# One selective-scan layer: VectorE's chunk loop written out, cw made by ScalarE, a reordered chunk and a split last chunk

**Profiler page.** How to read it: one execution, slowest core, us unless ns; L and a number is a source line. 1 busy time by engine, 2 the same in 40 slices (tenths; PEclk the granted TensorE clock), 3 DMA queues, 4 the chain that set the end, 5 groups by cost and what they waited for, 6 DMA issues and landing times.

```text
span 696.2 us, 17194 instructions
## 1 busy us (share of the span) xinstructions
PE 642.3 (92%) x4465; PEld 424.0 (61%) x4465; DVE 655.2 (94%) x2113; ACT 542.7 (78%) x1345; POOL 119.3 (17%) x229
## 2 busy tenths in 40 slices
PE   8799999999999999999999999999999999987965
PEld 6667666666665666666566666656666665643532
DVE  5557999999999999999999999999999999999993
ACT  4577888987878798787879878787988878887550
POOL 0112133111111121111112111111211111132100
PEclk9989999999999999999999999999999999999795
DMA  5489986767787666778867677786667778667500
GB/s 142 138 215 231 232 211 172 208 169 185 188 211 198 176 183 173 181 188 211 205 169 185 172 180 191 208 207 175 182 167 183 193 203 218 166 163 179 144 8 8
DMA packets 75051, 123.93 MB, mean 178 GB/s; under 512 B 8544, under 2 KB 21112, under 8 KB 75016
## 3 DMA queue, kind: packets, MB, share of 16 engines
q1 hardware_dynamic: 75024, 123.62, 69.0%
HBM read 110.97 MB, written 12.58 MB: 177 GB/s over the span
## 4 chain that ended last, share of the span: by engine, by line
DVE 66%; issue 22%; PE 2%; ACT 2%; DVEq 0%; POOL 0%; ACTq 0%; POOLq 0%
DVE pre L571 43%; DVE h L579 22%; DVE yg L587 1%; PE pv L458 1%; ACT xv L759 1%; PE py L425 0%; PE pv L455 0%; ACT zx L730 0%; ACT xnT L711 0%; PE pv L445 0%; PE pv L380 0%; ACT xh L704 0%; DVEq L651 0%; ACT ygT L771 0%; PE pv L363 0%
## 5 line engine op out<-in xcount | busy, mean ns | idle before, releaser
L571 DVE SCALAR_TENSOR_TENSOR pre<-h,ad,xv 128x256 f32<-128x256 f32 x768 | 338.1, 480 | 11.1 <-ACT xv L759 10.9
L759 ACT ACTIVATE xv<-xv,bc 128x512 f32<-128x512 f32 x384 | 272.9, 747 | 0.0
L579 DVE TENSOR_SCALAR h<-pre 128x256 f32<-128x256 f32 x1024 | 254.7, 290 | 0.1
L425 PE MATMUL py<-h,cw 128*32 128x512 f32 x1024 | 138.2, 612 | 23.7 <-DVE h L579 23.6
L347 PEld LDWEIGHTS pc<-diag,xr 128*128 128x128 f32 x1024 | 122.6, 193 | 26.7 <-issue 25.1
L347 PE MATMUL pc<-diag,xr 128*128 128x128 f32 x1024 | 134.1, 280 | 1.4 <-ACT xr L670 1.2
L571 DVE SCALAR_TENSOR_TENSOR pre<-h,ad,pv 128x256 f32<-128x256 f32 x256 | 110.8, 473 | 5.7 <-issue 3.2
L730 ACT ACTIVATE zx<-pv,cols 128x48 f32<-128x48 f32 x248 | 52.5, 364 | 62.8 <-PE pv L380 62.8
L923 POOL TENSOR_SCALAR ad<-th,acol 128x16 f32<-128x16 f32 x32 | 18.6, 581 | 348.0 <-ACT th L741 338.7
L336 PEld LDWEIGHTS pg<-xt,win 128*128 128x128 f32 x512 | 59.7, 191 | 23.2 <-issue 22.5
L336 PE MATMUL pg<-xt,win 128*128 128x128 f32 x512 | 65.3, 281 | 0.5 <-ACT sg L765 0.5
(11 more groups left out here) (81 smaller groups left out, 658.0 us busy)
## 6 DMA issues: line engine op xcount, KB each, us to landing
xv<-xn_scratch SPq DMA_DIRECT2D x384, 256.0 KB, 4.8
xn_scratch<-xn SPq DMA_DIRECT2D x32, 256.0 KB, 2.1
xt<-in_xT SPq DMA_DIRECT2D x32, 128.0 KB, 2.1
xtb<-in_xT SPq DMA_DIRECT2D x32, 128.0 KB, 2.1
out<-fin SPq DMA_DIRECT2D x32, 128.0 KB, 1.7
win<-in_w_in SPq DMA_DIRECT2D x2, 512.0 KB, 5.1
wout<-in_w_out SPq DMA_DIRECT2D x1, 512.0 KB, 6.5
rows<-in_rows SPq DMA_DIRECT2D x1, 100.0 KB
```

The costliest lines, as they stand in the source:

```text
L425: mm = pe.matmul(py[k % 2][32 * q:32 * q + 32, :], c_of[:, 128 * r + 32 * q:128 * r + 32 * q + 32], h[:, (4 * r + q) % 8, :], start=False, ...
L571: dve.scalar_tensor_tensor(out=pre[:, half], in0=h[:, (s - 1) % 8, half], scalar=ad[k % 2][:, s:s + 1], in1=v[:, half], op0=ALU.mult, op1= ...
L579: dve.tensor_scalar(h[:, s % 8, half], pre[:, half], -CLIP, CLIP, ALU.max, ALU.min).then_inc(s_h[e], 1)
L759: act.activation(xv[j][:, n, :], xv[j][:, n, :], ACT.Copy, scale=bc[j][:, 0, s:s + 1]).then_inc(s_v, 1)
```

**Old kernel.**

- time, median of 3 runs: 697.72 us (696.37 to 698.58)
- the profiled execution: time, span: 698.05 us, 696.2 us
- VectorE (DVE) busy: 655.2 us (94%), 2113 instructions
- TensorE (PE) busy; its weight loads: 642.3 us (92%); 424.0 us (61%)
- ScalarE (ACT) busy: 542.7 us (78%)
- GpSimd (POOL) busy: 119.3 us (17%)
- granted TensorE clock, mean: 0.974 of full speed

**Computes.**

```python
xr, gate = split(x @ W_in.T, 2);  xr = xr + cond[:, None, :]          # x (8, 512, 256), inner width 512
xc = silu(causal depthwise conv, 4 taps, of xr, + b_conv)
xn = layernorm(xc) * ln_g + ln_b
Bm, Cm, dt = split(xn @ W_xproj.T, 3);  dt = tanh(dt @ W_dt.T + b_dt) * 0.01      # 16 states
Ad = 1 - dt * tanh(A_log);  Bd = Bm * min(norm(xn), 1)
h = clip(h * Ad[t] + Bd[t] (outer) xn[t], -10, 10);  y[t] = Cm[t] . h              # 512 steps in order
out = x + ((y + D * xn) * silu(gate)) @ W_out.T
```

**Modification.**

- VectorE's program for all 32 chunks is written out instead of looping over chunks 4 to 27.
- GpSimd's `spread_rows`, which made cw from the spread coefficients, is gone. TensorE transposes that third of zx instead of multiplying it by tsel, and ScalarE copies the result from PSUM into cw; the step products now wait for it too.
- TensorE's, ScalarE's and GpSimd's work within a chunk has another order from the second chunk on; how many chunks ahead each piece is done is the same.
- In the last chunk TensorE has filler products and adds the residual ahead of the last y group; the gating, the turn and the output projection behind it are in two halves.

```diff
--- before.py
+++ after.py
@@ -129,7 +129,7 @@
         zx = sb("zx", [128, 3, NS, NB])
         w0 = sb("w0", [128, NS * NB])
         th = sb("th", [128, T])
-        bc = [sb(f"bc{j}", [128, 2, T]) for j in range(2)]
+        bc = [sb(f"bc{j}", [128, T]) for j in range(2)]
         ad = [sb(f"ad{j}", [128, T]) for j in range(2)]
         cw = [sb(f"cw{j}", [128, 4, 136]) for j in range(2)]
 
@@ -148,7 +148,7 @@
         py = [psum(f"py{j}") for j in range(2)]
         pc = psum("pc")
         pg = psum("pg")
-        Z, BLK, OUT = slice(0, 48), 64, slice(0, 256)
+        Z, BLK, TURNED, OUT = slice(0, 48), 64, slice(128, 256), slice(0, 256)
 
         s_first = sem("s_first")
         s_win = sem("s_win")
@@ -382,9 +382,10 @@
 
             def row_coef(i, k):
                 pe.wait_ge(s_zx, num(i, k, 1, 1))
-                for n in range(3):
-                    mm = pe.matmul(pv[1][:, BLK + T * n:BLK + T * n + T], zx[:, n, :, :].rearrange("p s b -> p (s b)"),
-                                   tsel, start=True, stop=True)
+                for n, kind in enumerate((0, 2)):
+                    pe.matmul(pv[1][:, BLK + T * n:BLK + T * n + T], zx[:, kind, :, :].rearrange("p s b -> p (s b)"),
+                              tsel, start=True, stop=True)
+                mm = pe.transpose(pv[1][:, TURNED], zx[:, 1, :, :].rearrange("p s b -> p (s b)"), ident[:, :])
                 mm.then_inc(s_blk, 1)
 
             def step_products(i, k, waits_xn=True):
@@ -392,6 +393,7 @@
                 pe.wait_ge(s_w0, num(i, k, 1, 1))
                 pe.wait_ge(s_xn, num(i, k, 1, 1))
                 pe.wait_ge(s_bc, num(i, k, 1, 1))
+                pe.wait_ge(s_cw, num(i, k, 1, 1))
                 if waits_xn:
                     pe.wait_ge(s_xn, num(i, k, 1, 2))
                 if from_chunk(i, k, 2):
@@ -437,56 +439,81 @@
                     mm = pe.matmul(pg[:, :], xtb[k % 2][:, kt, :], win[:, kt, DI:], start=(kt == 0), stop=(kt == KT - 1))
                 mm.then_inc(s_gate, 1)
 
-            def turn_y(i, k, last=False):
+            def turn_y(i, k):
                 pe.wait_ge(s_ygs, num(i, k, 1, 1))
-                if not last:
-                    pe.wait_ge(s_pre[1], num(i, k, T, T + 3))
+                pe.wait_ge(s_pre[1], num(i, k, T, T + 3))
                 for m in range(MT):
                     mm = pe.transpose(pv[2][:, 128 * m:128 * m + 128], yg[:, 128 * m:128 * m + 128], ident[:, :])
                 mm.then_inc(s_yt, 1)
 
-            def project_out(i, k, last=False):
-                pe.wait_ge(s_yts, num(i, k, 1, 1))
+            def residual(i, k):
+
                 if from_chunk(i, k, 1):
                     pe.wait_ge(s_fin, num(i, k))
-                if not last:
-                    pe.wait_ge(s_pre[1], num(i, k, T, T + 4))
                 for kt in range(KT):
                     pe.matmul(pv[3][:, OUT][:, 128 * kt:128 * kt + 128], xtb[k % 2][:, kt, :], ident[:, :],
                               start=(kt == 0), stop=False)
+
+            def project_out(i, k):
+                pe.wait_ge(s_yts, num(i, k, 1, 1))
+                pe.wait_ge(s_pre[1], num(i, k, T, T + 4))
+                residual(i, k)
                 for m in range(MT):
                     mm = pe.matmul(pv[3][:, OUT], ygT[:, m, :], wout[:, m, :], start=False, stop=(m == MT - 1))
                 mm.then_inc(s_o, 1)
 
+            def filler(bank, n):
+
+                for j in range(n):
+                    pe.matmul(bank[:, :], diag[:, 0, 0, :], win[:, 0, 0:DI], start=True, stop=True)
+
+            def last_turn(i, k, e):
+
+                pe.wait_ge(s_ygs, num(i, k, 1, e + 1))
+                for m in range(2 * e, 2 * e + 2):
+                    mm = pe.transpose(pv[2 - 2 * e][:, 128 * m:128 * m + 128], yg[:, 128 * m:128 * m + 128], ident[:, :])
+                mm.then_inc(s_yt, 1)
+
+            def last_out(i, k, e):
+
+                pe.wait_ge(s_yts, num(i, k, 1, e + 1))
+                for m in range(2 * e, 2 * e + 2):
+                    mm = pe.matmul(pv[3][:, OUT], ygT[:, m, :], wout[:, m, :], start=False, stop=(m == MT - 1))
+                if e == 1:
+                    mm.then_inc(s_o, 1)
+
             def window(i, k, c):
                 if c >= 1:
                     y_group(i, k - 1, 3)
+                skip(i, k)
+                if c + 1 < NCH:
+                    token_coef(i, k + 1)
                 if c + 2 < NCH:
                     turn_xhat(i, k + 2, pv[0])
-                if c + 1 < NCH:
-                    token_coef(i, k + 1)
-                skip(i, k)
                 if c + 3 < NCH:
                     conv(i, k + 3, 0)
                 if c >= 1:
                     turn_y(i, k - 1)
+                if c + 3 < NCH:
+                    conv(i, k + 3, 1)
                 y_group(i, k, 0)
-                if c + 1 < NCH:
-                    row_coef(i, k + 1)
                 if c + 2 < NCH:
                     turn_back(i, k + 2, pv[0])
                 if c + 3 < NCH:
-                    conv(i, k + 3, 1)
+                    conv(i, k + 3, 2)
                 if c >= 1:
                     project_out(i, k - 1)
+                if c + 3 < NCH:
+                    conv(i, k + 3, 3)
                 y_group(i, k, 1)
-                if c + 3 < NCH:
-                    conv(i, k + 3, 2)
-                    conv(i, k + 3, 3)
+                if c + 1 < NCH:
+                    row_coef(i, k + 1)
                 gate(i, k, min(4, NCH - c))
-                y_group(i, k, 2)
                 if c + 1 < NCH:
                     step_products(i, k + 1, c + 2 < NCH)
+                if c == NCH - 1:
+                    filler(pc, 2)
+                y_group(i, k, 2)
                 if c + 4 < NCH:
                     project(i, k + 4)
 
@@ -551,9 +578,13 @@
                 pair(i)
             pair(14, 14)
             pair(15, 15)
+            residual(15, 1)
+            filler(pc, 3)
             y_group(15, 1, 3)
-            turn_y(15, 1, last=True)
-            project_out(15, 1, last=True)
+            for e in range(2):
+                last_turn(15, 1, e)
+            for e in range(2):
+                last_out(15, 1, e)
 
 
         @block.vector
@@ -646,13 +677,14 @@
             dve.wait_ge(s_zx, 1)
             dve.tensor_scalar(w0[:, :], zx[:, 0, :, :].rearrange("p s b -> p (s b)"), round0, None, ALU.mult).then_inc(s_w0, 1)
             dve.wait_ge(s_zero, 3)
-            pair(0, 0)
-            pair(1, 1)
-            with dve.Fori(MAIN.start, MAIN.stop) as i:
-                pair(i)
-            pair(14, 14)
-            pair(15, 15)
-            gated(15, 1)
+            for i in range(NCH // 2):
+                pair(i, i)
+            dve.wait_ge(s_sg, NCH)
+            dve.wait_ge(s_yt, NCH - 1)
+            dve.wait_ge(s_yg, 4 * NCH)
+            for e in range(2):
+                half = slice(256 * e, 256 * e + 256)
+                dve.tensor_tensor(yg[:, half], py[1][:, half], sg[:, half], ALU.mult).then_inc(s_ygs, 1)
 
 
         @block.scalar
@@ -736,11 +768,13 @@
                 if from_chunk(i, k, 1):
                     act.wait_ge(s_ad, num(i, k))
                 if from_chunk(i, k, 2):
-                    act.wait_ge(s_cw, num(i, k, 1, -1))
                     act.wait_ge(s_v, num(i, k, COPIED, -COPIED))
-                act.activation(th[:, :], pv[1][:, BLK + 2 * T:BLK + 3 * T], ACT.Tanh, bias=bdt).then_inc(s_th, 1)
-                act.activation(bc[k % 2][:, :, :].rearrange("p n t -> p (n t)"), pv[1][:, BLK:BLK + 2 * T], ACT.Copy
-                               ).then_inc(s_bc, 1)
+                act.activation(th[:, :], pv[1][:, BLK + T:BLK + 2 * T], ACT.Tanh, bias=bdt).then_inc(s_th, 1)
+                act.activation(bc[k % 2][:, :], pv[1][:, BLK:BLK + T], ACT.Copy).then_inc(s_bc, 1)
+                if from_chunk(i, k, 2):
+                    act.wait_ge(s_yg, num(i, k, 4, -4))
+                act.activation(cw[k % 2][:, :, 0:128].rearrange("p r (q n) -> p r q n", q=4)[:, :, :, 0:NB],
+                               pv[1][:, TURNED].rearrange("p (q r n) -> p r q n", q=4, r=4), ACT.Copy).then_inc(s_cw, 1)
 
             def round_weights(i, k):
 
@@ -756,7 +790,7 @@
                 if n == 0:
                     act.wait_ge(s_bc, num(i, k, 1, 1))
                 act.wait_ge(s_xv[j][n], turn(i, k, 16, 16))
-                act.activation(xv[j][:, n, :], xv[j][:, n, :], ACT.Copy, scale=bc[j][:, 0, s:s + 1]).then_inc(s_v, 1)
+                act.activation(xv[j][:, n, :], xv[j][:, n, :], ACT.Copy, scale=bc[j][:, s:s + 1]).then_inc(s_v, 1)
 
             def gate_silu(i, k):
                 act.wait_ge(s_gate, num(i, k, 1, 1))
@@ -777,41 +811,44 @@
                 act.activation(fin[k % 2][:, :], pv[3][:, OUT], ACT.Copy).then_inc(s_fin, 1)
 
             def steps(i, k, c):
+                if c >= 1:
+                    scale_v(i, k, 5)
+                    scale_v(i, k, 6)
+                if c + 3 < NCH:
```

(71 more changed lines are left out.)

**Estimate beforehand.** VectorE alone was taken to set the pace, with everything else hidden behind it. From 697.7 us came off 8.4 (loop), 5 (cw), 1 (head) and 4.5 (tail): 678.8 us, range 674.5 to 686.

**Outcome.** New time over old: 0.9697, so faster.

The changed kernel took 676.15 us (median of 4 runs, 675.45 to 677.45), the kernel before beside it 697.42 us (median of 4, 696.37 to 698.58). The ratio is 0.9697, with a 95% interval of 0.9674 to 0.972: 21.3 us, or 3%, faster. The profiled executions have spans of 674.9 us and 696.2 us.

A forecast was written before the change was run, and what follows sets the result against it.

The forecast's parts named there:

- The loop: VectorE's hardware loop: two chunks take 40.56 us against 39.86 in straight-line code; twelve passes give back 8.4 us.
- GpSimd's write of cw: In every chunk it lengthens a VectorE instruction group; moving it to ScalarE saves 0.16 us each, 5 us over 30 chunks.
- The head: Chunk 1: scaling steps 5 to 10 earlier gains about 1.5 us; ScalarE's extra copy in first chunks costs about 0.5 us.
- The tail: Last y group and projection: fillers shorten the former from 1.93 to 1.07 us; with halves and early residual, 4.5 us gained.
- The way to no gain: Step coefficients leave ScalarE later; step products 1 us late in each of 30 chunks would give 709 us; slower given 0.03.

**Why the prediction was right, and which term was too small.**

The forecast was a faster kernel, 678.8 us in a range of 674.5 to 686; 676.15 us were measured. The parts below are read from VectorE's starts in the traces and not from the medians: these mix in the head, where TensorE's granted clock differs from execution to execution by some 2 us of the total.

**Main cause.** VectorE's scan is a chain of instructions without slack, so the kernel became faster by what each of its chunks became shorter. Of 21.3 us, 8 came from writing out its loop: with the loop alone put back the kernel took 683.69 us, 7.5 us more, and VectorE's stretch from the first to the last gating grew by 8.0 us. Another 5.1 to 5.8 us came from taking one small instruction per chunk off GpSimd: with cw, the weights of the y products, alone made there again the kernel took 680.19 us, 4.0 us more with a faster head, that stretch grew by 5.1 us, and each chunk took 19.89 instead of 19.72 us.

**The loop: said 8.4 us, measured 8.0 and 8.3.** The step compared two chunks of straight-line code with two of the loop in one trace of the kernel before (39.86 and 40.56 us). It held, and the same edit made alone in the kernel before gave 8.3 us by VectorE's stretch (688.07 us in all). The price of 0.70 us for two chunks was right partly by luck. GpSimd's write fell under a clip pair in the loop (0.23 us lost) and under a `pre` pair outside (0.17 us), so some 0.1 us of it was not the loop's, and one of the two chunks outside took 19.97 us instead of 19.89, since the way into the loop costs 0.08 us; the two nearly cancel, and 0.69 us were measured. Also, 12 passes have 11 turns, and the waits at the first two turns were 0.34 and 0.31 us, not 0.29 as the longest. About half of the 8.0 us lies in the turns, 11 of 0.36 us; the other half is spread over the steps, which are 1.21 us apart in the loop and 1.19 to 1.20 outside. In the loop's program stand register instructions, which work out the values that waits compare with: 780 in the trace for 384 steps, two per step, and none where the loop is written out and the waits are for constants. That these instructions cause the 0.01 us is likely but not shown alone. The Trainium skill, "Perfetto Trace Analysis", section "Sequencer Loop", says that a sequencer starts control instructions itself and pushes engine instructions into a queue; the trace agrees so far that time is lost (0.29 us marked as issue at each turn) with no other engine waited for.

**GpSimd's write of cw: said 5 us, measured 5.1 alone and 5.8 beside the loop.** The step took a longer VectorE instruction that coincided with GpSimd's for its effect, one such dent per chunk. With the product made twice there were two dents and 20.11 us per chunk instead of 19.89, which shows that the instruction itself is the cause. Its size depends on what it falls on: 0.17 us on a `pre` pair, 0.23 us on a clip pair. The Trainium skill, "SBUF — State Buffer", section "Who interferes with whom", says that GpSimd shares a port pair with VectorE, and that an instruction of VectorE with two inputs in SBUF contends with a GpSimd instruction that reads SBUF. The traces agree for this product: `pre` reads h and xv, and lost 0.17 us. But the loss was a part of GpSimd's 0.65 us and not all of it, and its decay instruction on 16 columns, which reads SBUF too and took 1.12 us in the trace, left no dent (VectorE's pairs beside it took 0.87 and 0.49 us). That the ports are the way by which the product slows VectorE was not tested by itself.

**The head: said 1 us net, chunk 1 alone gave 2.4. This is the term that was too small.** The forecast gave the new order 1.5 us and charged 0.5 us for ScalarE's extra copy in the first chunks. Chunk 1 fell from 22.15 to 19.73 us, all three waits of VectorE for scaled xv gone. The waits read before (0.83, 0.72 and 0.34 us) are 1.9 us and not 1.5, and a wait costs more than its mark: with the old order alone put back (677.75 us) the three were marked 2.04 us in sum and the chunk took 22.05 us, 2.32 us more. The copy cost less than charged. VectorE's wait for the first product was 2.61 or 2.62 us in the four traces with the copy and 2.47 us in the four without, so 0.15 us at the start; and from the first `pre` to the first gating two traces without it took 31.49 and 31.76 us, and one with it 31.57 us, all at the full granted clock. That the changed kernel came to its first gating 0.35 us earlier than the kernel before (59.12 against 59.47 us) cannot be told from the differences between executions: with the fillers left out, which changes nothing in this part, it came there at 59.74 us.

**The tail: said 4.5 us, measured 4.8.** Without the fillers 2.2 us of it were lost (678.85 us): the last y group took 1.93 us instead of 1.06 and the output projection 3.05 us instead of 1.99, at a granted clock of 0.60 instead of 1.00. The other 2.5 us are what is left for the halves and the early residual; these were not run by themselves. In the traces 2.0 us of them lie between the start of the last y group and ScalarE's last copy (9.22 us before, 7.19 us in the kernel with halves and early residual and without fillers) and 0.5 us behind that copy, and of the latter no run shows the cause.

**What remains.** With 5.1 us for cw the parts make 8.0 + 5.1 + 2.4 + 0.35 + 4.8 = 20.65 us of 21.3. The other 0.65 us belong to cw. The kernel before and the changed one with VectorE's loop put back both have the loop, and from the second gating to the last full one they take 585.95 and 580.14 us: 5.8 us, 0.21 us in each steady chunk (20.10 and 20.45 against 19.89 and 20.24 us). They differ there by cw and by the order, and the order alone moved this stretch by 0.1 us only. So beside the loop the write of cw cost 0.21 us a chunk and not 0.17. This fits where the dents lie: 25 of 30 on the clip pair in the kernel before, 12 with its loop written out, none with cw alone put back on GpSimd.

**The way to no gain did not happen.** It was that the step products, now behind ScalarE's late coefficients, would reach VectorE late. After, they are done by 307.23 + 1.14 = 308.4 us for a chunk that begins at 311.91 us, 3.5 us ahead; VectorE had no wait for xv or pv after chunk 0. In the kernel before they had 2.6 us to spare (317.15 + 1.14 = 318.3 us for a chunk that begins at 320.88 us).

**What to carry to other kernels.**

When one engine is busy without a gap, look at the distance from step to step and not at its waits: two stretches of one trace that do the same work in loop and in straight-line code, or with and without a neighbour's instruction on top, give the price of each before anything is built (8.4 and 5 us forecast, 8.0 and 5.1 to 5.8 measured). Choose the two stretches so that they differ in one thing only. Here writing out the loop of the engine that sets the pace was enough to gain, while the other engines kept theirs, and nothing was seen against it but two delays of 0.15 us in chunks 14 and 23, of unknown cause, which stood in each kernel with the loop written out and in neither with the loop. An instruction moved to an engine with slack costs what it delays at the next handing over and not its duration: ScalarE's copy takes 0.28 us, and cost 0.15 us once, at the start, and nothing in the steady chunks.

**What the runs showed of the hardware.**

The granted TensorE clock early in the span differs between executions of much the same code, and what the first chunks lose by it is not made up later. The windows from 35 to 50 us, after and with the loop put back (columns as above):

```profile
35.00:50.00 15.00, 14.62 (x92) 10.10 (x92) 8.03 (x28) 11.99 (x34) 2.71 (x6) 0.88 0.82 204
```

```profile
35.00:50.00 15.00, 14.06 (x102) 9.45 (x102) 10.30 (x35) 13.67 (x38) 2.84 (x6) 1.00 0.87 229
```

and the timelines of VectorE, first after, then with the loop back, where nothing differs in this part of the program:

```profile
38.67 0.88 DVE L602 SCALAR_TENSOR_TENSOR pre<-h,ad,xv 128x256 f32<-128x256 f32 x2 [3.12 <-ACT xv L793]
45.55 0.88 DVE L602 SCALAR_TENSOR_TENSOR pre<-h,ad,xv 128x256 f32<-128x256 f32 x2 [3.20 <-ACT xv L793]
```

```profile
38.77 0.88 DVE L602 SCALAR_TENSOR_TENSOR pre<-h,ad,xv 128x256 f32<-128x256 f32 x2 [1.93 <-ACT xv L797]
44.47 0.88 DVE L602 SCALAR_TENSOR_TENSOR pre<-h,ad,xv 128x256 f32<-128x256 f32 x2 [2.01 <-ACT xv L797]
```

At a clock of 0.88 VectorE waited 6.32 us in these two places and at 1.00 it waited 3.94 us: 2.4 us, as much as the whole new order is worth. It is about the distance between the lower and the upper times of one kernel (675.45 to 677.45 us). Effects of this size have to be read from stretches that lie behind the head.
